# Two of the four early modulation chunks are issued from ScalarE's DMA queue instead of SyncE's

## The chip, the cores and the metric

The kernel runs on all 8 cores of one Trainium2 chip. Every core works alone on one half (128 tokens) of one of the four batch elements, with its own copy of the weights, and no core waits for another. The metric is the device time of the slowest core, in microseconds (us); a kernel's time is the median of its runs.

## What is computed

The reference is one transformer block with modulated layer norms. Cut to what matters here:

```python
mod = (_silu(L0_c) @ L0_wmod).reshape(B, 6, 1, -1)          # c: (4, 512), wmod: (512, 6 * 512)
sa, ca, ga, sb, cb, gb = mod[:, 0], ..., mod[:, 5]
h = _layernorm(x) * (1 + ca) + sa                            # x: (4, 256, 512)
q, k, v = h @ Wq + bq, h @ Wk + bk, h @ Wv + bv              # 512 -> 32 heads x 128; q, k RMS-normalised
x = x + ga * (softmax(q k^T * scale) v @ Wo + bo)
h = _layernorm(x) * (1 + cb) + sb
x = x + gb * (h @ W.T + bias + lora(h))
```

`sa` and `ca`, the shift and the scale of the first layer norm, are the "early" modulation. Nothing of the 32 heads can be computed before them, since `h` needs both.

## The kernel before, in words

The program is written engine by engine. Each engine runs its own list in order and waits on semaphores; nothing is scheduled by a compiler or a planner. SyncE (SP) issues almost all loads, in one hand-written order: `c` (2 KB), the two token tiles of `x` (256 KB each, 128 rows of 2 KB), the four chunks of the early modulation's weights (`load_mod1(0)` to `load_mod1(3)`, 512 KB each, 128 rows of 4 KB, the last one in two halves with a semaphore each), and then the weights of the heads in pairs, `k` and `q` in turn (`load_stream`), 512 KB a pair. The first six items of the head stream go out without a wait; the later ones wait until a buffer is free.

ScalarE (ACT) begins with two small loads on its own queue: `vec` (80 KB: the biases and gains of q, k, v) and `lora_col` (512 bytes). Then it computes the exponential for `silu(c)`, later the square root of the layer norm's variance, and from then on its share of the heads' work.

The front of the kernel runs so:

- VectorE (DVE) finishes `silu`, then takes the statistics of the two `x` tiles as each lands (L483), the variance, the reciprocal root with a Newton step, and writes the normalised `x` as `xn` (L494). Only then does it start on the modulation: for chunks 1, 2 and 3 in turn it weighs the scale half of the chunk (`weigh_scale`, four instructions each, L528 and L533) and copies results out (`modulation1`).
- TensorE (PE) runs 20 warm-up matmuls, then `mod1_columns(0)` on chunk 0 (L792), then the transposes of `xn` (L816), then `mod1_columns(1)`, `(2)`, `(3)`, then the keys of the first two heads (L827), queries (L800) and, from the third head on, keys in three float32r products (L805). It takes them in this order whatever lands first.
- ScalarE turns the transposed `xn` into `h` (`affine`, L331), chunk by chunk of 128 features, as the modulation's columns come.
- `vec` and `lora_col` are first read when DVE has split `h` (`gain`, L544) and when the first keys get their bias.

After the front come 16 pairs of heads of keys and queries (PE without a break), then the values, attention and projection, the feed-forward part and the store.

Of the kernel before, what the change touches and what calls it, by code (L numbers as in the profile page):

```python
# [67 lines left out]
def after(eng, sem, n):  # L68
    if n > 0:
        eng.wait_ge(sem, n)  # L70


def adaln_block(nc, x, c_col, wmod_early, wmod_late, wk, wq, wv, wo, vecs, rows, w_ffn, lora_a_t, lora_b_t, lora_w, out):
    ctx = ExitStack()
    with ctx:
# [3 lines left out]
        def sem(name):  # L79
            return ctx.enter_context(nc.semaphore(name))  # L80
# [47 lines left out]
        mod_w1 = wv_raw[:, :].rearrange("p (i k m) -> p i k m", i=KT, k=KT)  # L128
# [35 lines left out]
        mod1_in = [sem(f"mod1_in{i}") for i in range(KT)]  # L164
# [50 lines left out]
        @block.sync  # L215
        def _(sp):
            def load_mod1(i):
                if i + 1 < KT:
                    sp.dma_start(mod_w1[:, i], wmod_early[i]).then_inc(mod1_in[i], 16)  # L219
                    return  # L220
                sp.dma_start(mod_w1[:, i, 0:KT // 2], wmod_early[i, :, 0:KT // 2]).then_inc(mod1_in[i], 16)
                sp.dma_start(mod_w1[:, i, KT // 2:], wmod_early[i, :, KT // 2:]).then_inc(mod1_last_in, 16)

            def load_stream(i):

                j, p = STREAM_ORDER[i]
                if i >= RAW:
                    held, m = STREAM_ORDER[i - RAW]
                    if held == "k" and m:
                        sp.wait_ge(w_lo_done, 2 * m)  # L230
                    elif held == "k":
                        sp.wait_ge(k_mm, 1)
                    else:
                        sp.wait_ge(q_mm, m + 1)
                src = (wq if j == "q" else wk)[p]
                if (j, p) in BY_HEAD:
                    for n in range(2):
                        sp.dma_start(raw_pair[:, i % RAW, n], src[:, n]).then_inc(head_in[p][n], 16)  # L238
                else:
                    sp.dma_start(raw_pair[:, i % RAW], src).then_inc(raw_in[i % RAW], 16)  # L240

            def load_wv(c):
                if c < WV_SLOTS:
                    sp.wait_ge(mod1_mm, KT)
                else:
                    sp.wait_ge(wv_lo, c - WV_SLOTS + 1)
                sp.dma_start(raw_chunk[:, c % WV_SLOTS], wv[c // KT, :, c % KT]).then_inc(wv_in[c % WV_SLOTS], 16)

            def load_wo(n):
                after(sp, wo_mm, n - WO_RAW + 1)  # L250
                sp.dma_start(wo_raw[:, n % WO_RAW], wo[n * HD:(n + 1) * HD, :]).then_inc(wo_in[n % WO_RAW], 16)

            def load_mod2(m):

                if m == 2:
                    sp.wait_ge(mod2_weighed, KT - 1)
                sp.dma_start(mod_stage[STAGE[m]], wmod_late[m]).then_inc(mod2_in[m], 16)

            sp.dma_start(c_sb[:, :], c_col).then_inc(c_in, 16)
            for t in range(TT):  # L260
                sp.dma_start(x_sb[:, t, :], x[t * P:(t + 1) * P, :]).then_inc(x_in[t], 16)
            load_mod1(0)
            load_mod1(1)
            load_mod1(2)
            load_mod1(3)
            load_stream(0)
            load_stream(1)
            load_stream(2)
            load_stream(3)
            for i in range(4, STREAM):  # L270
                load_stream(i)
                if i >= STREAM // 4 and i % 2 and i // 2 - STREAM // 8 < WV_SLOTS:
                    load_wv(i // 2 - STREAM // 8)
                if i >= STREAM - WO_RAW:
                    load_wo(i - STREAM + WO_RAW)
            sp.dma_start(row_bc[:, :, :], rows.rearrange("(o a) d -> o a d", o=1).to_broadcast([P, 2, D])).then_inc(rows_in, 16)
            sp.wait_ge(q_mm, PAIRS)
            sp.wait_ge(w_lo_done, H - 2)
            load_mod2(0)
            for c in range(WV_SLOTS, WV_SLOTS + LEAD):  # L280
                load_wv(c)
            for n in range(H):
                if n + WV_SLOTS + LEAD < CHUNKS:
                    load_wv(n + WV_SLOTS + LEAD)
                if n in MOD_LOAD:
                    load_mod2(MOD_LOAD[n])
                if n == 3 * HPG:
                    sp.dma_start(ffn, w_ffn).then_inc(ffn_in, 16)
                if n == 3 * HPG + 3:
                    sp.dma_start(lora_a, lora_a_t).then_inc(lora_in, 16)  # L290
                    sp.dma_start(lora_b, lora_b_t).then_inc(lora_in, 16)
                if n + WO_RAW < H:
                    load_wo(n + WO_RAW)
            for j, cols in enumerate(PIECES):
                sp.wait_ge(out_ready, j + 1)
                sp.dma_start(out[:, cols], result[:, cols]).then_inc(stored, 16)
            sp.wait_ge(stored, 16 * len(PIECES))
# [9 lines left out]

        @block.scalar
        def _(act):
            act.dma_start(vec[:, :, :], vecs).then_inc(small_in, 16)  # L310
            act.dma_start(lora_col[:, 0:1], lora_w).then_inc(small_in, 16)
            act.wait_ge(const_ready, 1)
# [768 lines left out]
```

## Time and profile before

| | us |
|---|---|
| median of 3 runs | 222.85 (222.42 to 223.77) |
| the profiled execution's own time | 222.45 |
| span of its slowest core, first to last instruction | 220.6 |
| around the span in that execution | 1.85 |
| spans of the 8 cores | 218.6 to 220.6 |
| PE busy, slowest core | 213.3 (97%) |
| DVE busy, ACT busy | 147.8 (67%), 112.2 (51%) |

All times below count from the start of a core's span. Instructions of SP, and the DMA issues of ACT, are marked SPq and ACTq; an issue is short, and what it moves lands later. An idle time in square brackets is that of the engine just before the row's instruction, with what ended it. Several instructions of a line that follow each other are one row, with their count. PE's float32 matmuls show as two records each.

### The profile page before, as it was taken

What the parts mean: (1) busy time and instruction counts of PE and PEld (TensorE: products, weight loads), DVE (VectorE), ACT (ScalarE), POOL (GpSimd) and SP (SyncE); (2) the same over time, 40 slices, a digit from 0 to 9 for tenths busy, and PEclk for the clock granted to TensorE, in tenths of its full rate; (3) what the DMA queues carried; (4) which work ended last, traced back from release to release, by engine and by line L of the source; (5) the groups of instructions that cost most, each with busy time, mean ns of one, the idle gap of its engine ahead of it and who ended that gap; (6) DMA issues with size and microseconds to landing.
All of it is one profiled execution on the core that took longest, in us unless ns stands there. A gap on an engine that the chain in (4) does not pass through costs nothing.

```text
span 220.6 us, 3978 instructions; the slowest of 8 cores (218.6 to 220.6 us)
## 1 busy us (share of the span) xinstructions
PE 213.3 (97%) x1348; PEld 181.9 (82%) x1348; DVE 147.8 (67%) x389; ACT 112.2 (51%) x257; POOL 0.9 (0%) x8
## 2 busy tenths in 40 slices
PE   6799999999999999999999999999999999999985
PEld 6789999999999999997877767677777777775865
DVE  0586577784838599847667596687758567756551
ACT  5023545533334564635875666576747476455430
POOL 1000000000000000000000000000000000000000
DMA  3999999999998992077338947997898332233001
GB/s 89 308 310 324 288 255 319 258 220 292 258 303 258 306 316 111 3 234 241 48 95 159 316 150 234 234 277 209 153 369 217 122 97 55 91 95 118 27 0 48
DMA packets 17155, 43.07 MB, mean 195 GB/s; under 512 B 2160, under 2 KB 2672, under 8 KB 16496
## 3 DMA queue, kind: packets, MB, share of 16 engines
q1 hardware_dynamic: 16848, 42.74, 67.1%
q8 instruction: 11, 0.18, 0.4%
q10 hardware_dynamic: 288, 0.08, 0.2%
q14 instruction: 8, 0.07, 0.1%
HBM read 42.55 MB, written 0.26 MB: 194 GB/s over the span
## 4 chain that ended last, share of the span: by engine, by line
PE 76%; DMA 10%; SPq 4%; DVE 3%; issue 3%; ACT 2%; DVEq 0%; ACTq 0%
PE bank L860 20%; PE bank L805 15%; PE bank L916 11%; DMA w_raw<-wk 10%; PE bank L800 8%; PE bank L886 6%; PE bank L908 6%; PE bank L898 3%; PE bank L1010 2%; SPq L238 1%; PE bank L949 1%; DVE w_lo L514 1%; PE bank L923 1%; ACT w_hi L322 1%; SPq L219 1%
## 5 line engine op out<-in xcount | busy, mean ns | idle before, releaser
L860 PE MATMUL bank<-w_hi,hcat 128*128 128x512 f32 x128 | 45.3, 434 | 0.0
L805 PE MATMUL bank<-hcat,w_hi 128*128 128x256 f32 x240 | 44.8, 287 | 0.2 <-DVE w_lo L514 0.2
L805 PEld LDWEIGHTS bank<-hcat,w_hi 128*128 128x128 f32 x240 | 37.2, 191 | 0.6 <-issue 0.3
L805 PE MATMUL bank<-hcat,w_lo 128*128 128x256 f32 x120 | 33.9, 283 | 0.0
L800 PE MATMUL bank<-h,w_raw 128*128 128x128 f32 x256 | 31.0, 275 | 0.0
L800 PEld LDWEIGHTS bank<-h,w_raw 128*128 128x128 f32 x256 | 30.0, 192 | 0.1
L916 PE MATMUL bank<-wo_raw,oT 128*128 128x512 f32 x58 | 29.7, 594 | 0.0
L860 PEld LDWEIGHTS bank<-w_hi,hcat 128*128 128x128 f32 x128 | 23.8, 189 | 4.7 <-DVE v L644 0.4
L630 DVE CUSTOM_DVE_ANT_0 work<-bank,rk 128x256 f32<-128x256 f32 x32 | 13.6, 424 | 20.2 <-PE bank L886 18.9
L514 DVE TENSOR_TENSOR w_lo<-w_raw,w_hi 128x1024 fp32r<-128x1024 f32 x14 | 17.1, 1221 | 13.9 <-ACT w_hi L322 13.9
L322 ACT ACTIVATE w_hi<-w_raw 128x1024 fp32r<-128x1024 f32 x14 | 14.8, 1058 | 20.8 <-issue 19.2
L860 PE MATMUL bank<-w_lo,hcat 128*128 128x512 f32 x64 | 25.2, 394 | 0.0
L407 ACT ACTIVATE work<-bank 128x256 f32<-128x256 f32 x32 | 12.3, 384 | 22.7 <-PE bank L898 22.6
L401 ACT ACTIVATE work<-work,negmax,rms 128x256 f32<-128x256 f32 x32 | 19.2, 600 | 8.8 <-DVE negmax L633 8.7
L805 PEld LDWEIGHTS bank<-hcat,w_lo 128*128 128x128 f32 x120 | 22.9, 191 | 0.0
L578 DVE TENSOR_TENSOR w_lo<-wv_raw,w_hi 128x512 fp32r<-128x512 f32 x32 | 21.8, 684 | 0.4 <-ACT w_hi L358 0.4
L898 PEld LDWEIGHTS bank<-ident,work 128*128 128x128 f32 x64 | 8.6, 143 | 15.8 <-issue 11.2
L908 PEld LDWEIGHTS bank<-work,v 128*128 128x128 f32 x128 | 18.9, 190 | 3.0 <-issue 0.7
L908 PE MATMUL bank<-work,v 128*128 128x128 f32 x128 | 19.6, 275 | 0.3 <-ACT oT L413 0.3
L358 ACT ACTIVATE w_hi<-wv_raw 128x512 fp32r<-128x512 f32 x32 | 19.5, 622 | 0.0
L886 PE MATMUL bank<-kT,qT 128*128 128x256 f32 x64 | 19.0, 382 | 0.0
L349 ACT ACTIVATE work<-kT 128x512 f32<-128x512 f32 x15 | 9.4, 625 | 14.8 <-DVE kT L554 14.8
(139 smaller groups left out, 274.8 us busy)
## 6 DMA issues: line engine op xcount, KB each, us to landing
w_raw<-wq SPq DMA_DIRECT2D x16, 512.0 KB, 7.9
wv_raw<-wv SPq DMA_DIRECT2D x32, 256.0 KB, 7.6
wo_raw<-wo SPq DMA_DIRECT2D x32, 256.0 KB, 4.6
w_raw<-wk SPq DMA_DIRECT2D x14, 512.0 KB, 8.8
w_raw<-wmod_late SPq DMA_DIRECT2D x2, 1024.0 KB, 7.5
v<-wmod_late SPq DMA_DIRECT2D x2, 1024.0 KB, 9.1
wv_raw<-wmod_early SPq DMA_DIRECT2D x3, 512.0 KB, 8.4
w_raw<-wk SPq DMA_DIRECT2D x4, 256.0 KB, 11.3
```

Of the source, the lines that this page charges most:

```text
L322: nc.scalar.activation(hi_pair[:, p % SPLIT], raw_pair[:, SLOT["k", p]], ACT.Copy).then_inc(w_hi_done, 2)
L358: nc.scalar.activation(hi_chunk[:, c % WV_SLOTS], raw_chunk[:, c % WV_SLOTS], ACT.Copy).then_inc(wv_hi, 1)
L401: nc.scalar.activation(prob[n % PROBS], scaled[n % 2], ACT.Exp, scale=rms[:, 4, 0:1], bias=negmax[:, n % 2:n % 2 + 1], accum_out=rowsum[:, ...
L514: nc.vector.tensor_tensor(lo_pair[:, p % SPLIT], raw_pair[:, SLOT["k", p]], hi_pair[:, p % SPLIT].bitcast(F32), ALU.subtract).then_inc(w_l ...
L578: nc.vector.tensor_tensor(lo_chunk[:, s], raw_chunk[:, s], hi_chunk[:, s].bitcast(F32), ALU.subtract).then_inc(wv_lo, 1)
L800: return mm(q_place(n), raw_pair[:, SLOT["q", n // 2], n % 2, k, :], h[:, k, 0:OWN], start=k == 0, stop=k == KT - 1)
L805: last = mm(k_place(n), lhs[:, s, n % 2, k, :], hcat[:, k, rhs], start=k == 0 and i == 0, stop=k == KT - 1 and i == 2)
L860: last = mm(v_bank[t][:, :], hcat[:, k, lhs], rhs[:, s], start=k == 0 and i == 0, stop=k == KT - 1 and i == 2)
L886: mm(s_bank[n % 2][:, 0:S], qT[:, n], kT[:, n], start=True, stop=True).then_inc(s_mm, 1)
L898: last = nc.tensor.transpose(t_bank[n % 2][:, k * P:(k + 1) * P], prob[n % PROBS][:, k * P:(k + 1) * P], ident[:])
L908: last = mm(o_place(n), v[:, n // HPG, k, n % HPG * HD:(n % HPG + 1) * HD], pT[n % 2][:, k, :], start=k == 0, stop=k == TT - 1)
L916: mm(sum_bank[:, :], oT[:, n % 2], wo_raw[:, n % WO_RAW], start=n == 0, stop=n == GATED_WO - 1).then_inc(wo_mm, 1)
```

## The change

Chunks 0 and 1 of the early modulation's weights are no longer issued by SP after `x`, but by ACT as its first two instructions, ahead of `vec` and `lora_col`. SP goes from `x` straight on to chunk 2. Destinations, semaphores, sizes and every reader stay as they were.

```diff
             for t in range(TT):
                 sp.dma_start(x_sb[:, t, :], x[t * P:(t + 1) * P, :]).then_inc(x_in[t], 16)
-            load_mod1(0)
-            load_mod1(1)
             load_mod1(2)
             load_mod1(3)
             load_stream(0)
...
         @block.scalar
         def _(act):
+            for i in range(2):
+                act.dma_start(mod_w1[:, i], wmod_early[i]).then_inc(mod1_in[i], 16)
             act.dma_start(vec[:, :, :], vecs).then_inc(small_in, 16)
             act.dma_start(lora_col[:, 0:1], lora_w).then_inc(small_in, 16)
             act.wait_ge(const_ready, 1)
```

## Rows read from the trace of the kernel before

**Rows 1.** The list of cores: span and mean granted TensorE clock.

```profile
core 4: 220.0 us, clock 1.000
core 5: 220.6 us, clock 1.000
core 7: 218.6 us, clock 1.000
```

**Rows 2.** Stretches of core 5: length, each engine's busy time, clock, DMA share, GB/s.

```profile
28.00:93.00 65.00, 64.78 (x549) 64.28 (x548) 48.69 (x81) 31.66 (x60) 0.00 (x0) 1.00 0.83 244
93.00:140.00 47.00, 46.95 (x235) 36.28 (x234) 32.17 (x104) 29.02 (x75) 0.00 (x0) 1.00 0.67 190
```

**Rows 3.** The chain that ended last, core 5: start, duration, what.

```profile
10.41 15.32 DMA w_raw<-wk
```

**Rows 4.** Timeline of core 5, 0 to 30: start, duration, engine, line, operation, idle before.

```profile
0.74 0.41 ACTq L310 DMA_DIRECT2D vec<-vecs  x1
...
1.17 0.89 SPq L261 DMA_DIRECT2D x_sb<-x  x2
1.18 0.45 ACTq L311 DMA_DIRECT2D lora_col<-lora_w  x1
...
2.10 2.19 SPq L219 DMA_DIRECT2D wv_raw<-wmod_early  x3
...
3.06 0.19 ACT L315 ACTIVATE silu<-c_sb 128x4 f32<-128x4 f32 x1
3.27 1.28 ACT L317 ACT_TABLE_LOAD   x1
...
3.70 0.16 DVE L479 TENSOR_TENSOR silu<-silu,c_sb 128x4 f32<-128x4 f32 x1
...
8.03 0.69 DVE L483 BATCH_NORM_STATS2 stats<-x_sb 128x6 f32<-128x512 f32 x1 [1.83 <-DMA x_sb<-x]
...
9.48 2.02 PE L792 MATMUL bank<-silu,wv_raw 128*128 128x128 f32 x16 [1.40 <-DMA wv_raw<-wmod_early]
...
11.46 0.28 DVE L528 TENSOR_SCALAR work<-wv_raw,silu 128x128 f32<-128x128 f32 x1
...
11.60 1.09 PE L816 MATMUL bank<-ident,early 128*128 128x128 f32 x8
...
16.29 3.67 PE L827 MATMUL bank<-h,w_raw 128*128 128x256 f32 x16
...
19.28 0.18 DVE L544 TENSOR_TENSOR gain<-vec 128x32 f32<-128x32 f32 x1
...
28.25 0.30 PEld L805 LDWEIGHTS bank<-hcat,w_hi 128*128 128x128 f32 x2 [0.25 <-DVE w_lo L514]
```

**Rows 5.** The same view of core 7.

```profile
6.01 0.69 DVE L483 BATCH_NORM_STATS2 stats<-x_sb 128x6 f32<-128x512 f32 x1 [1.14 <-DMA x_sb<-x]
...
15.27 3.67 PE L827 MATMUL bank<-h,w_raw 128*128 128x256 f32 x16
```

**Rows 6.** The same view of core 4.

```profile
13.21 0.29 DVE L528 TENSOR_SCALAR work<-wv_raw,silu 128x128 f32<-128x128 f32 x1 [1.20 <-DMA wv_raw<-wmod_early]
...
16.41 3.67 PE L827 MATMUL bank<-h,w_raw 128*128 128x256 f32 x16
```

**Rows 7.** Stretches of core 5 in the first 9 us, columns as in group 2.

```profile
2.50:4.50 2.00, 2.00 (x11) 2.00 (x11) 0.51 (x3) 1.97 (x4) 0.00 (x0) 1.00 0.36 80
...
6.00:9.00 3.00, 2.08 (x19) 1.89 (x17) 1.13 (x4) 0.00 (x0) 0.00 (x0) 1.00 0.99 309
```

**Rows 8.** DMA queues, core 7, 2.5 to 3.5: SP's is q1, ACT's q10; packets, MB, share.

```profile
q1 hardware_dynamic: 130, 0.24, 173.0%
q10 hardware_dynamic: 119, 0.00, 6.7%
```

**Rows 9.** Line L219 of core 5: SP's issues of chunks 0 to 2, and their landings.

```profile
L219 SPq DMA_DIRECT2D wv_raw<-wmod_early x3: 429/429/1247, 2.1 to 3.0; - x3
...
DMA to landing us min/median/max: 7.2/8.4/10.0
```

## The prediction

> **What bounds the kernel now.** I read the list of cores first: the slowest, core 5, has a span of 220.6 us, the fastest shown 218.6, all at a granted clock of 1.000, the 2.4 GHz level [rows 1]. The stretches come next: from 28 to 93 us PE is busy for 64.78 of 65.00 us and from 93 to 140 for 46.95 of 47.00 [rows 2]. So from the first key products on, PE is the bound, and a core's span is, almost one for one, the moment at which PE starts on the keys (L827) plus a constant. The rows agree: core 7 starts them at 15.27 [rows 5], core 4 at 16.41 [rows 6], core 5 at 16.29 [rows 4], and the spans are 218.6, 220.0 and 220.6, with core 5 losing a little more later. What the change is worth is thus read from the first 16 us, and on the cores that start last.
>
> The timelines say what ends last there, and it differs by core. On core 5 DVE waits 1.83 us for the second tile of `x`, until 8.03 [rows 4]. From there everything follows: DVE starts weighing chunk 1 at 11.46 without a wait for a DMA, PE transposes from 11.60, and the keys start at 16.29 [rows 4]. That is 8.26 us from the landing of `x` to the keys: 3.43 us of layer norm and 4.83 us of weighing and column sums. On core 7 `x` is there at 6.01 [rows 5]; the same 8.26 us would give 14.27, the keys start at 15.27, so that there a chunk, not `x`, was late. On core 4 DVE waits 1.20 us for chunk 2, until 13.21, and the keys follow 3.20 us later [rows 6]. So the slowest core is set by `x`, the next one by chunk 2, which stays in SP's queue; chunks 0 and 1, which move, are the limit on neither.
>
> The chain of core 5 shows something else: the load of key weights issued at 10.41 lands 15.32 us later, at 25.73 [rows 3], and PE loses 0.25 us to it at 28.25 [rows 4]. A start of the keys up to 0.25 us later is absorbed there.
>
> The traffic behind it has two phases. Between 2.5 and 4.5 us core 5 moves 80 GB/s at a DMA share of 0.36, from 6 to 9 us 309 GB/s at 0.99 [rows 7]. In the first phase 0.16 MB went where 0.62 MB could have gone; 0.46 MB is 1.5 us of the later rate. I don't know from the rows what holds the engines then; it isn't the issuing, since SP has issued three chunks within 2.19 us from 2.10 on [rows 4].
>
> **The change part by part.**
>
> ACT's issues. ACT issues two more transfers first. SP's issues of the same chunks take 0.429 us at the median and 1.247 at worst [rows 9], so ACT's exponential moves from 3.06 to about 3.9, and to at most 5.6. Its `silu` product, ready at 3.86 [rows 4], comes at 4.7 (at most 6.4). It is read by chunk 0's products, which start at 9.48, and stands ahead of the statistics on DVE; the second statistics start at 8.03 on core 5 and 6.01 on core 7 [rows 4, 5]. The table load of 1.28 us for the square root moves from 3.27 to 4.1 and ends at 5.4 (at most 7.1), and the root cannot be wanted before those statistics are done. Cost 0 at the likely end; without that cover it would be 0.86 us. The issues of the two queues don't slow each other in the rows: `lora_col` took 0.45 us beside `x`'s 0.89 for two [rows 4], and a chunk alone 0.43 [rows 9]. The Trainium skill (Perfetto Trace Analysis, DMA Instruction — HWDGE) says that the descriptor generator is shared by the issuing sequencers and locked for one of them; by that, ACT's two issues could hold up `x` by about one issue, an estimate of +0.4 us on this sum, which the rows just named don't bear out.
>
> `vec` and `lora_col` go out about 0.86 us later and land behind two chunks. They are first read at 19.28 [rows 4], 8 us after even the old landing of chunk 1 (2.57 + 8.4 = 10.97, from rows 9 and the issues 0.47 apart). Cost 0.
>
> SP's order. SP saves two issues, 0.94 us, so everything from chunk 2 on is queued that much earlier. But the key load issued at 10.41 lands only at 25.73 [rows 3]: it waits for the bytes ahead of it, whose number doesn't change. Worth 0 unless the engines start to be full earlier.
>
> Chunks 0 and 1 themselves are issued at 0.74 and about 1.2 instead of 2.10 and 2.57, 1.4 us sooner. Earlier landing has no reader: PE's 2.02 us on chunk 0 end at 11.50 where the transposes of `xn` start at 11.60 anyway [rows 4], and chunk 1 is weighed only after `xn`. Gain 0 on a core set by `x`.
>
> What `x` pays. Today `x` shares the engines with nothing but small vectors. Core 7 shows how sharing goes: from 2.5 to 3.5 us SP's queue moved 130 packets and ACT's 119, although these were a few bytes each and those `x` rows [rows 8]. The queues take turns, packet by packet. After the change the packets taking turns with `x`'s rows of 2 KB are chunk rows of 4 KB. The second tile's 128 rows then let about 128 chunk rows pass, 0.52 MB more, which at 309 GB/s is 1.7 us. Against that stands the empty phase: with two full queues up to 1.5 us of it could be filled; the rows show neither end, so I take half, 0.75 us. Net, `x` lands about 0.95 us later on the slowest core. Bounds: nothing or a small gain if the turns cost nothing; and 10.97 - 8.03 = 2.94 us if both chunks pass entirely and nothing is filled, since `x` would land no later than all these bytes land now.
>
> Sum: +0.95 for `x`, -0.25 absorbed at 28.25, 0 for the rest: +0.7 us. On the profiled execution's 222.45 that is 223.15; its time is 0.4 below the median of the runs, 222.85, so I add it there: about 223.6. PE would idle about 1 us longer ahead of the transposes; it idled 1.40 us before 9.48 already [rows 4] at an unchanged clock, so I price no loss of clock.
>
> **The rivals.**
>
> A, the forecast: `x` is delayed by taking turns, +0.05 to +1.75 us, 222.9 to 224.6, centre 223.6. For it: rows 8, and that the slowest core is set by `x`. Against it: 0.36 of the engines' time used in the empty phase, so that the second queue might run in the gaps.
>
> B, faster: the second queue fills the empty phase, `x` comes no later, and everything behind, chunk 2 too, comes earlier. Place: the first 4.5 us; it decides if more than about 0.4 MB of the chunks is moved by then beside `x`. On core 5 `x` could gain up to 2 us (core 7's 6.01), but then core 4's chunk 2 rules: 16.41 less at most 1.5. At most -1.4 us, half of it likely: 222.85 - 0.7 = 222.15. The missing cover for `lora_col`'s many tiny packets speaks for it, since they no longer take turns with `x`.
>
> C, no change: all transfers share the same engines, the order in which `x` lands is unchanged within 0.3 us, and only 0.94 us of SP's issue time is saved, which no one waits for: 222.85. The rows for it are the late landing in rows 3 and the missing reader of chunks 0 and 1. The Trainium skill (DMA: Bandwidth & Descriptors, Issuing engines are not separate DMA queues) has this as a rule: using a second issuing engine saves only the time of issuing, usually small.
>
> D, clearly slower: on the slowest core both chunks go ahead of the second tile, and nothing is filled: `x` lands near 10.97, +2.94 - 0.25 = +2.7 us, 225.55. It decides once `x` lands after about 10.5. Core 5's `x`, already 2 us later than core 7's on the same bytes [rows 4, 5], shows how far a late core can fall.
>
> **How the numbers follow.** A 0.48, B 0.23, C 0.17, D 0.12. The prediction is A's 223.6. The range of 221.8 to 225.1 takes in A, C, nearly all of B and the lower edge of D, and leaves out less than 2 in 10. About 1% (2.2 us) is what a measurement of this kernel can tell from no change. B at its best is -1.4, so faster by over 1% gets only 0.02; slower by over 1% is D, 0.11; within 1% the rest, 0.87.
>
> **What would show it.** In the profile after: ACT's issues of `wmod_early` at 0.74 and 1.2, its exponential near 3.9; the second statistics (L483) on the slowest core near 9 instead of 8.03 (A), at or below 8 (B, C), above 10.5 (D); PE's products on chunk 0 early, and then an idle stretch before the transposes that ends on DVE, not on a DMA; no wait for `vec` at 19 to 21; and L827 8.26 us after the second statistics start wherever `x` rules. A span that moves without L827 moving would show the reasoning wrong, as would a wait for chunk 2 or the key loads that is longer than now.

## The result and the profile after

The changed kernel takes 227.46 us (median of 5 runs; four of them lie between 226.21 and 227.61, with a median of 227.34), the kernel before 222.96 us in the same comparison (5 runs, 222.42 to 224.90). The ratio is 1.0193, with a 95% interval of 1.0151 to 1.0236: 4.3 us slower. Runs in which some cores' mean granted clock lay below 0.9 are left out of ratios and ranges, here one of 248.02 us; on the chip of the last three experiments most runs of either kernel had such cores among 4 to 7, so those three are read from cores 0 to 3. The profiled execution took 227.23 us, with a span of 225.4 us. I had predicted 223.6.

The list of cores of the changed kernel, which answers to [rows 1]:

```profile
core 0: 221.6 us, clock 0.992
...
core 2: 220.2 us, clock 1.000
...
core 5: 225.4 us, clock 0.985
```

Two things differ from before. The cores now lie 5 us apart, and the granted clock, which was 1.000 on every core shown before, is below that on all cores but core 2, which is also the fastest.

The timeline of core 5 answers to [rows 4]. Lines of the changed kernel stand one higher than before (L483 is now L484, L816 L817, L827 L828):

```profile
0.74 0.37 SPq L260 DMA_DIRECT2D c_sb<-c_col  x1
0.74 0.88 ACTq L310 DMA_DIRECT2D wv_raw<-wmod_early  x2
...
1.17 0.89 SPq L262 DMA_DIRECT2D x_sb<-x  x2
...
6.03 0.21 ACT L316 ACTIVATE silu<-c_sb 128x4 f32<-128x4 f32 x1 [1.26 <-DMA c_sb<-c_col]
...
8.75 1.95 PE L793 MATMUL bank<-silu,wv_raw 128*128 128x128 f32 x16
...
10.11 0.69 DVE L484 BATCH_NORM_STATS2 stats<-x_sb 128x6 f32<-128x512 f32 x1 [3.26 <-DMA x_sb<-x]
...
11.72 0.69 DVE L484 BATCH_NORM_STATS2 stats<-x_sb 128x6 f32<-128x512 f32 x1 [0.92 <-DMA x_sb<-x]
...
15.30 1.97 PE L817 MATMUL bank<-ident,early 128*128 128x128 f32 x8 [4.60 <-DVE early L495]
...
22.04 3.67 PE L828 MATMUL bank<-h,w_raw 128*128 128x256 f32 x16
...
25.04 0.18 DVE L545 TENSOR_TENSOR gain<-vec 128x32 f32<-128x32 f32 x1
```

Read it in two steps. First, `x`: DVE waits 3.26 us for the first tile and 0.92 us for the second, until 11.72, where it was 8.03 before: 3.69 us later. Second, what follows `x`: from the second statistics to the keys it took 8.26 us before and takes 10.32 us now, 2.06 us more with the same instructions. The eight transposes last 1.97 us instead of 1.09 [rows 4], and they come after PE had idled 4.60 us. Together that makes the keys 5.75 us late, 22.04 instead of 16.29.

The stretches of core 5 show what happened to PE there (columns as in [rows 2]; the granted clock is the third number from the right):

```profile
10.00:12.00 2.00, 0.70 (x7) 0.50 (x5) 0.97 (x2) 0.00 (x0) 0.00 (x0) 1.00 1.05 335
12.00:14.00 2.00, 0.00 (x0) 0.00 (x0) 1.48 (x8) 0.20 (x1) 0.00 (x0) 0.94 0.93 260
14.00:16.00 2.00, 0.70 (x4) 0.70 (x5) 1.86 (x7) 0.00 (x0) 0.00 (x0) 0.50 1.05 350
16.00:18.00 2.00, 2.00 (x11) 2.00 (x11) 1.86 (x8) 0.57 (x1) 0.00 (x0) 0.50 1.05 306
18.00:20.00 2.00, 2.00 (x11) 2.00 (x11) 0.66 (x4) 0.35 (x1) 0.00 (x0) 0.50 0.92 330
20.00:24.00 4.00, 4.00 (x27) 3.79 (x26) 2.66 (x10) 1.36 (x3) 0.00 (x0) 0.93 0.50 198
```

PE does nothing from 12 to 14 us, the granted clock goes from 1.00 to 0.50, which is the lower level of 1.2 GHz, and it stays there through the transposes and the column sums until after 20 us. DMA is busy until 20 us, at a share of 0.92 to 1.05, with bytes that are wanted later. Of the 4.60 us that PE idles, 3.69 are `x`'s lateness and 0.80 come from chunk 0's products, which end at 10.70 instead of 11.50: being early, they only lengthened the idle stretch.

The span grew by 4.8 us and not by 5.75. Before, core 5's span was the start of its keys plus 204.3 us, where the other cores had 203.3 to 203.9; now it is that plus 203.4 us, about the same as core 2's 203.2 (16.98 and 220.2). So core 5 takes 0.95 us less from its keys on than before: PE is busy there for 199.50 us instead of 200.30, and idle for 3.86 instead of 4.01. What made it slower before, the rows don't show.

### The profile page after: what moved, and what is told of

Read it like the earlier page. It is cut to its first block, busy times and chain, and to the rows that moved or that the text cites. A ratio compares the mean times of both kernels' runs of the same rounds, so it can differ in the third digit from the quotient of the medians.

```text
span 225.4 us, 3978 instructions; the slowest of 8 cores (220.2 to 225.4 us)
## 1 busy us (share of the span) xinstructions
PE 215.2 (95%) x1348; PEld 184.7 (82%) x1348; DVE 148.8 (66%) x389; ACT 113.4 (50%) x257; POOL 0.9 (0%) x8
## 4 chain that ended last, share of the span: by engine, by line
PE 88%; DMA 4%; DVE 4%; issue 1%; ACT 1%; SPq 0%; DVEq 0%; ACTq 0%
PE bank L861 19%; PE bank L806 19%; PE bank L801 13%; PE bank L917 10%; PE bank L887 6%; PE bank L909 6%; DMA x_sb<-x 4%; PE bank L899 3%; PE bank L793 2%; PE bank L1011 2%; PE bank L828 2%; PE bank L950 1%; PE bank L924 1%; PE bank L817 1%; PE bank L933 1%
```

## The experiments

Three theories stood at the start. Theory 1: `x` is late because the chunks' rows go ahead of its own or take turns with them, and PE's clock falls in the longer idle stretch. Theory 2: ACT's own work is late, because two more issues stand ahead of it. Theory 3: a transfer on ACT's queue is slow or harmful in itself. Each run's time is a median; its ratio, with the 95% interval, is to the kernel before on the same chip, whose medians there were 222.77 (first four runs), 222.18 (next four) and 222.55 us (the four after). "In the mean" is the mean over the eight cores of the start of the second statistics, worked out from the row of each core's timeline in the one profiled execution of a run: 6.9 us in the kernel before, 10.3 in the changed one.

**PE kept busy.** The changed kernel, with twelve products of no use issued on PE after those of chunk 0, into a bank that is free then.

```diff
+            for i in range(12):
+                mm(bank[4][:, 0:P], ones[:], ident[:], start=True, stop=True)
```

> The changed kernel with 12 more warm-up matmuls on PE between chunk 0's products and the transposes (about 0.32 us each, 3.8 us in all). Theory 1 (x lands late because the two chunks take turns with it on the DMA engines, and the longer idle of PE then costs it the clock): x lands as late as in the changed kernel (second statistics near 11.7 us on the slowest core), but no core's granted clock falls to 0.50 in the front, x to keys is back at about 8.3 us, and the time is about 2 us below the changed kernel's: 225 to 226, ratio to the kernel before near 1.011. Theory 2 (ACT's own work is late and holds the front): the clock plays no part, 227 to 228. Theory 3 (ACT's queue is slow in itself): no statement on the clock; x as late as before.

It took 225.43 us (225.05 to 226.43), ratio 1.0133 [1.0095, 1.017], with a granted clock of 0.999 or 1.000 on every core of the profiled execution. Core 5's timeline:

```profile
11.49 0.69 DVE L484 BATCH_NORM_STATS2 stats<-x_sb 128x6 f32<-128x512 f32 x1 [1.24 <-DMA x_sb<-x]
...
15.06 1.10 PE L819 MATMUL bank<-ident,early 128*128 128x128 f32 x8 [1.60 <-DVE early L495]
...
19.61 3.67 PE L830 MATMUL bank<-h,w_raw 128*128 128x256 f32 x16
```

`x` is as late as in the changed kernel, but the transposes are back at 1.10 us and the way from `x` to the keys at 8.12 us. So the clock accounts for 227.34 - 225.43 = 1.9 us of the loss by the medians, 1.3 us by the two ratios (1.0193 and 1.0133, each known to about 0.9 us either way); the timeline of core 5 says 2.06. The rest, 2.7 to 3.0 us, stands with `x` late, but not all of it need be `x`: core 6 of this run has the longest span, 223.7 us, though its keys start at 18.36, and there PE is busy for only 64.16 of the 65 us from 28 to 93.

**The chunks first, on SP's queue.** The kernel before, with chunks 0 and 1 issued by SP ahead of `x`. ACT's queue is as before.

```diff
-            for t in range(TT):
-                sp.dma_start(x_sb[:, t, :], x[t * P:(t + 1) * P, :]).then_inc(x_in[t], 16)
             load_mod1(0)
             load_mod1(1)
+            for t in range(TT):
+                sp.dma_start(x_sb[:, t, :], x[t * P:(t + 1) * P, :]).then_inc(x_in[t], 16)
```

> ACT as in the kernel before; SP issues chunks 0 and 1 ahead of the two x tiles, all in its own queue. Theory 1: what counts is how many chunk bytes go before x, not the queue; x lands behind 1 MB of chunks, second statistics at 9.5 to 11.5 us, PE idles 3 us or more ahead of the transposes and loses the clock on several cores: 225.5 to 228. Theory 2 (ACT's lateness): ACT isn't touched, so near 223. Theory 3 (ACT's queue): near 223 to 224, less than half of the loss.

227.69 us, ratio 1.0239 [1.0195, 1.0283]; each core's clock fell, and the second statistics start at 10.85 us in the mean. Core 5's timeline:

```profile
9.82 0.69 DVE L483 BATCH_NORM_STATS2 stats<-x_sb 128x6 f32<-128x512 f32 x1 [0.74 <-DMA x_sb<-x]
...
13.39 1.97 PE L816 MATMUL bank<-ident,early 128*128 128x128 f32 x8 [3.42 <-DVE early L494]
...
20.33 3.67 PE L827 MATMUL bank<-h,w_raw 128*128 128x256 f32 x16
```

The same loss without a chunk on ACT: `x` late, PE idle for 3.42 us, transposes at 1.97 us. Which queue carries the chunks isn't the cause, and neither is ACT's work, which was not touched. The order of the bytes is.

**One chunk only.** The changed kernel, with chunk 1 back on SP.

```diff
+            load_mod1(1)
...
-            for i in range(2):
+            for i in range(1):
```

> The changed kernel with only chunk 0 on ACT's queue, chunk 1 back on SP's behind x. Theory 1: half the bytes take turns with x; x is late by about half as much (second statistics 9 to 10 us on the slowest cores instead of 11.7), the idle of PE is shorter and the clock falls on few cores or none: 224 to 225.5. Theory 2: ACT is late by half: a loss of about half, 225, but with x on time. Theory 3: same direction as theory 1.

225.02 us (223.11 to 225.62), ratio 1.008 [1.0045, 1.0115]. The second statistics start at 8.5 us in the mean, in an execution that was the fastest of the ten. So one chunk of 0.52 MB ahead of `x` costs 1.6 us of landing and two cost 3.4 us. At the 309 GB/s of [rows 7], 0.52 MB is 1.7 us and 1.05 MB 3.4 us: `x` pays for the chunks' bytes in full.

**ACT late, with nothing moved.** The kernel before, with ACT held until the first tile of `x` has landed.

```diff
+            act.wait_ge(x_in[0], 16)
```

> The kernel before, with ACT held until x's first tile has landed (about 4 to 5.7 us) ahead of its first table load, so that silu comes at about 6 to 7.5 us as in the changed kernel or later; no transfer is moved. Theory 1: hidden, 222.5 to 223.6. Theory 2 (ACT's lateness is the cost): 226 or more. Theory 3: 222.5 to 223.6.

222.81 us, ratio 1.0013 [0.9977, 1.0048]. ACT's exponential starts between 4.2 and 5.9 us instead of at 3.06 (4.4 to 6.0 in the changed kernel), and nobody waits for it. Theory 2 falls.

**The chunks on ACT, but late.** The changed kernel, with the two issues moved behind ACT's exponential, to about 3 us.

```diff
-            for i in range(2):
-                act.dma_start(mod_w1[:, i], wmod_early[i]).then_inc(mod1_in[i], 16)
...
+            for i in range(2):
+                act.dma_start(mod_w1[:, i], wmod_early[i]).then_inc(mod1_in[i], 16)
```

> Chunks 0 and 1 on ACT's queue as in the changed kernel, but issued only after vec, lora_col and ACT's exponential, at about 3.3 us instead of 0.74; SP as in the changed kernel. Theory 1: x's first tile is through or nearly, the second takes turns with chunk 0 for part of its rows; x lands 0.5 to 2 us later than in the kernel before, chunk 0 at about 9.5 us: 223.3 to 225.5, clearly below the changed kernel. Theory 3 (ACT's queue is slow in itself): chunk 0 lands later than 11 us and PE waits for it, not for x; 226 or more.

226.46 us, ratio 1.0174 [1.0114, 1.0234], above what theory 1 had expected, and as theory 3 had it for this run. `x` is on time again, but now the chunks are late. The timeline of core 3, the slowest:

```profile
6.98 0.69 DVE L484 BATCH_NORM_STATS2 stats<-x_sb 128x6 f32<-128x512 f32 x1 [0.62 <-DMA x_sb<-x]
...
12.13 2.02 PE L793 MATMUL bank<-silu,wv_raw 128*128 128x128 f32 x16 [2.81 <-DMA wv_raw<-wmod_early]
...
15.08 0.29 DVE L529 TENSOR_SCALAR work<-wv_raw,silu 128x128 f32<-128x128 f32 x1 [4.58 <-DMA wv_raw<-wmod_early]
```

And its DMA queues (packets, MB, share of the engines), from 6 to 8 us and then from 8 to 10 us:

```profile
q1 hardware_dynamic: 261, 0.73, 101.1%
q10 hardware_dynamic: 12, 0.05, 6.0%
...
q10 hardware_dynamic: 109, 0.43, 79.6%
q1 hardware_dynamic: 122, 0.22, 32.2%
```

SP had issued chunks 2 and 3 at 2.11 and 2.58, ACT chunk 0 at 2.86. From 6 to 8 us ACT's queue (q10) moves 12 packets beside SP's 261, from 8 us the two take turns, 109 against 122. So chunk 0 comes behind and then among chunks 2 and 3 and the key weights, which nobody needs yet. The loss has changed its place and kept its kind: an early operand is late because bytes for later go before it. On four other cores, where PE had idled 3.75 to 4.23 us, chunk 0's products then take 3.38 to 3.60 us instead of 2.02. On core 3 more is lost later: from 60 to 93 us PE is busy for 31.70 of 33.00. By itself this run doesn't clear ACT's queue of being slow; the run with the chunks first on SP and the next one do.

**`x` on ACT's queue.** The kernel before, with both tiles of `x` issued first by ACT, so that chunk 0 and the others start on SP at 1.17 us.

```diff
-            for t in range(TT):
-                sp.dma_start(x_sb[:, t, :], x[t * P:(t + 1) * P, :]).then_inc(x_in[t], 16)
...
+            for t in range(TT):
+                act.dma_start(x_sb[:, t, :], x[t * P:(t + 1) * P, :]).then_inc(x_in[t], 16)
```

> The two queues swapped: ACT issues the two x tiles first, SP goes from c straight to chunks 0 to 3. Theory 1: turns are the same with the queues changed; x starts 0.43 us earlier against the chunks than in the changed kernel, and still lands late, second statistics at 9 to 11 us, some cores lose the clock: 224.5 to 227.5. Theory 3: x on ACT's queue is at least as late as the chunks were there; no difference in sign, but vec and lora_col ahead would not matter. If x is on time (8 us or less) and the time near 223, theory 1 is wrong.

222.45 us, ratio 1.0014 [0.9988, 1.004], a miss: I had expected a loss by turns. The first tile's statistics start at 4.74 or 4.75 us on all eight cores, without a wait behind DVE's product for `silu`, so the tile had landed by then; before they started between 4.18 and 5.76. A queue that is slow in itself would have made it late: theory 3 falls. The second tile came at 8.1 us in the mean, 1.1 us later than before. That left two accounts. By time of issue: the tile had been issued 0.43 us ahead of chunk 0, in the changed kernel it was chunk 0 that had this lead. By turns, counted in packets: on SP's queue the 128 small packets of `c` stand ahead of chunk 0, so that `x`'s first tile took its turns with those and only the second with chunk 0's rows.

**The second tile alone on ACT.** The kernel before, with only `x`'s second tile issued first by ACT.

```diff
-            for t in range(TT):
-                sp.dma_start(x_sb[:, t, :], x[t * P:(t + 1) * P, :]).then_inc(x_in[t], 16)
+            sp.dma_start(x_sb[:, 0, :], x[0:P, :]).then_inc(x_in[0], 16)
...
+            act.dma_start(x_sb[:, 1, :], x[P:2 * P, :]).then_inc(x_in[1], 16)
```

> The kernel before with x's second tile issued by ACT ahead of vec and lora_col (0.74 instead of 1.64 us), the first by SP; chunks as before behind the first tile. Theory 1: the tiles take turns with each other, both 2 KB rows, and only the end of the second meets chunk 0; the second statistics come at 7 to 8.5 us on the slowest cores, no clock lost: 222 to 223.5. Theory 2: ACT's exponential is 0.45 us later, hidden.

222.58 us, ratio 1.001 [0.9979, 1.0041]. No difference.

**The small vectors late.** The kernel before, with `vec` and `lora_col` issued only after ACT's square root, so that nothing on ACT's queue meets `x`.

```diff
-            act.dma_start(vec[:, :, :], vecs).then_inc(small_in, 16)
-            act.dma_start(lora_col[:, 0:1], lora_w).then_inc(small_in, 16)
...
+            act.dma_start(vec[:, :, :], vecs).then_inc(small_in, 16)
+            act.dma_start(lora_col[:, 0:1], lora_w).then_inc(small_in, 16)
```

> The kernel before with vec and lora_col issued by ACT only after the square root of the first layer norm, near 8 to 9.5 us, instead of first. Theory 1: their 256 small packets no longer take turns with x's rows; the second statistics on the slowest cores come 0 to 1.5 us sooner, then chunk 2 or chunk 0 rules: 221.5 to 222.8. If x's lateness at the start has another cause, no change: 222.5 to 223.2. If the vectors now come too late for their first readers at 19 us: above 223.5, with a wait there.

222.79 us, ratio 1.0038 [1.0013, 1.0063]. `x` does come sooner, with its second statistics at 6.78 us at the latest instead of 8.03 and at 6.5 in the mean instead of 6.9, but the time doesn't follow; by the ratio it is a little longer. On four of the cores PE now stands ready before the key weights do; core 0's timeline:

```profile
15.49 3.72 PE L827 MATMUL bank<-h,w_raw 128*128 128x256 f32 x16 [0.60 <-DMA w_raw<-wk]
```

**The chunks behind the small vectors.** The changed kernel, with `vec` and `lora_col` issued ahead of the chunks, which go out at 1.66 and about 2.1 us, just behind `x`.

```diff
-            for i in range(2):
-                act.dma_start(mod_w1[:, i], wmod_early[i]).then_inc(mod1_in[i], 16)
             act.dma_start(vec[:, :, :], vecs).then_inc(small_in, 16)
             act.dma_start(lora_col[:, 0:1], lora_w).then_inc(small_in, 16)
+            for i in range(2):
+                act.dma_start(mod_w1[:, i], wmod_early[i]).then_inc(mod1_in[i], 16)
```

> The changed kernel with vec and lora_col ahead of the two chunks on ACT's queue: the chunks are issued at about 1.65 and 2.1 us, after x's first tile (1.17), instead of 0.74 and 1.2. Theory 1a (the transfers issued first go first, and only what is queued behind them takes turns): x's first tile is free again (second tile's statistics at 7.5 to 9 us), chunk 0 takes turns with the second tile only; 222.5 to 224.5, at most half of the loss. Theory 1b (turns alone, whatever the order of issue within a microsecond): x lands nearly as late as in the changed kernel, 10 us or more on the slowest cores: 226 or more.

223.85 us, ratio 1.0057 [1.0024, 1.009]. Two rows of core 6, the slowest:

```profile
5.53 0.69 DVE L484 BATCH_NORM_STATS2 stats<-x_sb 128x6 f32<-128x512 f32 x1 [0.70 <-DMA x_sb<-x]
...
9.31 0.69 DVE L484 BATCH_NORM_STATS2 stats<-x_sb 128x6 f32<-128x512 f32 x1 [3.09 <-DMA x_sb<-x]
```

The first tile is on time; the second shares with a chunk and comes at 8.25 us in the mean, 1.3 us late; the granted clock is 1.000 on every core. With the chunks issued 0.9 us later than in the changed kernel the ratio falls from 1.0193 to 1.0057. Both accounts fit: `x` now has the lead by time of issue, and by turns the 256 packets of the small vectors go with `c` and the first tile. This is the case that my forecast had described: the second tile alone takes turns, and the time rises by about 1 us. The change itself is another case.

**`x` on ACT, the small vectors on SP.** The kernel before, with `x` first on ACT, and `vec` and `lora_col` on SP behind its first key weights.

```diff
-            for t in range(TT):
-                sp.dma_start(x_sb[:, t, :], x[t * P:(t + 1) * P, :]).then_inc(x_in[t], 16)
...
+            sp.dma_start(vec[:, :, :], vecs).then_inc(small_in, 16)
+            sp.dma_start(lora_col[:, 0:1], lora_w).then_inc(small_in, 16)
...
-            act.dma_start(vec[:, :, :], vecs).then_inc(small_in, 16)
-            act.dma_start(lora_col[:, 0:1], lora_w).then_inc(small_in, 16)
+            for t in range(TT):
+                act.dma_start(x_sb[:, t, :], x[t * P:(t + 1) * P, :]).then_inc(x_in[t], 16)
```

> A version meant to beat both: both x tiles on ACT's queue from 0.74 on, SP goes from c to the chunks, and vec and lora_col go on SP's queue behind the first key weights, so that their small packets take turns with nothing. Theory 1a: x's second tile lands at 7.5 to 8.5 us on all cores, the chunks a little earlier than in the kernel before, vec near 16 us ahead of its reader at 19; 221.3 to 222.8. If vec comes too late: a wait at L544 and 223 or more.

222.35 us, ratio 1.0002 [0.9978, 1.0027]. As with `x` on ACT: the second tile comes at 8.2 us in the mean, and the time doesn't move.

**A short warm-up.** The kernel before, with 4 rounds of PE's warm-up products instead of 20, so that PE idles before chunk 0's products while `x` is on time.

```diff
-WARM, WARM_TAIL = 20, 5
+WARM, WARM_TAIL = 4, 5
```

> The kernel before with 4 instead of 20 warm-up matmuls, no transfer touched: PE idles from about 3 us to chunk 0's products at 8.5 to 10 us. It measures the clock's part by itself. Theory 1: on most cores the granted clock is at 0.50 in some of the stretch from 9 to 16 us, x to keys grows from 8.3 by 1 to 2.5 us with x on time: 223.8 to 225.5. If PE's idle has nothing to do with the clock: 222 to 223.

223.51 us (223.27 to 225.09), ratio 1.0033 [0.9999, 1.0067], less than I had expected. Core 1's timeline:

```profile
9.87 3.75 PE L792 MATMUL bank<-silu,wv_raw 128*128 128x128 f32 x16 [6.11 <-DMA wv_raw<-wmod_early]
...
18.30 3.67 PE L827 MATMUL bank<-h,w_raw 128*128 128x256 f32 x16
```

After 6.11 us without work the sixteen products take 3.75 us, against 2.02 us in [rows 4], although `x` was on time. So an idle PE runs slowly afterwards without any change in the transfers. The price here is 0.7 to 1.0 us (by the ratio and by the medians), with an interval that just takes in no change. (The granted clock of this run is listed as 1.000 on every core, against these durations; here the durations are what I go by.)

**`x` on both queues, the small vectors on SP.** The kernel before, with `x`'s second tile first on ACT and the small vectors behind SP's first key weights.

```diff
-            for t in range(TT):
-                sp.dma_start(x_sb[:, t, :], x[t * P:(t + 1) * P, :]).then_inc(x_in[t], 16)
+            sp.dma_start(x_sb[:, 0, :], x[0:P, :]).then_inc(x_in[0], 16)
...
+            sp.dma_start(vec[:, :, :], vecs).then_inc(small_in, 16)
+            sp.dma_start(lora_col[:, 0:1], lora_w).then_inc(small_in, 16)
...
-            act.dma_start(vec[:, :, :], vecs).then_inc(small_in, 16)
-            act.dma_start(lora_col[:, 0:1], lora_w).then_inc(small_in, 16)
+            act.dma_start(x_sb[:, 1, :], x[P:2 * P, :]).then_inc(x_in[1], 16)
```

> As the version with x on ACT's queue, but with only the second x tile on ACT (issued at 0.74) and the first on SP ahead of the chunks; vec and lora_col on SP behind the first key weights. Theory 1a: both tiles start at once, second statistics at 6 to 7.5 us, then chunk 1 or 2 rules as on the cores of the kernel before that were set by a chunk: 221.3 to 222.8.

222.34 us, ratio 0.9987 [0.9957, 1.0016]. `x` is early on every core, and chunks 1 and 2 are what the weighing waits for, by 0.5 to 1.8 us. No order that I tried up to here beats the kernel before by more than the measurement can tell: `x`, the chunks and the first key weights share the same bytes per microsecond, and whichever is favoured hands its wait to another.

**Three runs to tell turns from time of issue.** What is compared here are the spans of cores 0 to 3: 24 spans of each kernel (6 executions) against 28 of the kernel before, whose mean there is 219.6 us. The landings are the starts of the second statistics, as means of these four cores (kernel before 6.75 us, changed kernel 10.1, chunks behind the small vectors 8.4).

*Small packets ahead of `x`.* The run with the chunks behind the small vectors, and `c` loaded once more, to a place that nobody reads, between `c` and `x` on SP.

```diff
             sp.dma_start(c_sb[:, :], c_col).then_inc(c_in, 16)
+            sp.dma_start(c_dup[:, :], c_col).then_inc(dup_in, 16)
...
+            sp.wait_ge(dup_in, 16)
```

> The chunks on ACT behind vec and lora_col, as in the run that took 223.85 us (ratio 1.0057), with one thing added: SP loads c a second time, 2 KB in 128 small packets, to a place that nobody reads, between c and x. Account by turns: each queue moves its packets in its own order and the two queues swap packet for packet, so that position in the queue decides and a small packet counts as much as a large one. Then c meets vec, the second c meets lora_col, x's first tile meets chunk 0 and its second tile chunk 1: the first tile about 1.7 us later than in that run, the second statistics at 9.8 to 10.8 us in the mean instead of 8.25, PE idle long enough that the clock falls on most cores, 226 to 228 us. Account by time of issue: x's tiles go out at about 1.6 and 2.05, still level with or ahead of chunk 0 (1.66) and chunk 1 (2.1), so x keeps its place: second statistics at 8.3 to 9 us, 223.7 to 224.8 us.

The spans are 222.6 us in the mean, 3.0 us longer than before, and the clock is below 1.000 on three of the four cores. Core 2's timeline:

```profile
1.64 0.90 SPq L265 DMA_DIRECT2D x_sb<-x  x2
1.66 0.94 ACTq L316 DMA_DIRECT2D wv_raw<-wmod_early  x2
...
8.80 0.69 DVE L488 BATCH_NORM_STATS2 stats<-x_sb 128x6 f32<-128x512 f32 x1 [3.97 <-DMA x_sb<-x]
...
11.10 0.69 DVE L488 BATCH_NORM_STATS2 stats<-x_sb 128x6 f32<-128x512 f32 x1 [1.61 <-DMA x_sb<-x]
...
14.67 1.97 PE L821 MATMUL bank<-ident,early 128*128 128x128 f32 x8 [3.16 <-DVE early L499]
```

`x` was issued level with the chunks, 1.64 and 1.66, and its second tile is at 10.1 us in the mean, as late as in the changed kernel. From 6 to 8 us core 2's queues moved 86 packets (SP's, q1) and 102 (ACT's, q10):

```profile
q10 hardware_dynamic: 102, 0.37, 60.7%
q1 hardware_dynamic: 86, 0.15, 28.5%
```

The account by time of issue, with 8.3 to 9 us, falls; that by turns had 9.8 to 10.8.

*`c` on ACT.* The changed kernel, with the load of `c` moved from SP, ahead of `x`, to ACT, ahead of chunk 0.

```diff
-            sp.dma_start(c_sb[:, :], c_col).then_inc(c_in, 16)
...
+            act.dma_start(c_sb[:, :], c_col).then_inc(c_in, 16)
             for i in range(2):
```

> The changed kernel, with c (2 KB, 128 small packets) issued by ACT ahead of chunk 0 instead of by SP ahead of x. Account by turns: x's first tile meets c's small packets and passes, its second tile meets chunk 0 only: second statistics at 7.8 to 8.6 us in the mean instead of 10.3, clock at or near 1.000, 222.5 to 224.3 us. Account by time of issue: x goes out at 0.74 and 1.17, chunk 0 at 1.17, so this too expects x early, 222.5 to 224.3. An account by bytes alone, in which two chunks cost x what they weigh wherever they stand, expects the changed kernel's 226.5 to 227.6.

The spans are 220.3 us in the mean, 0.7 us longer than before, and `x`'s second tile is at 7.6 us instead of 10.1. So 2 KB in the other place give back 2.5 us of landing with both chunks where the change put them. The 0.7 us that is left is known to about 0.6 either way; part of it is a wait for chunk 1, as on core 0:

```profile
12.17 0.29 DVE L529 TENSOR_SCALAR work<-wv_raw,silu 128x128 f32<-128x128 f32 x1 [1.33 <-DMA wv_raw<-wmod_early]
```

*The control.* The kernel before, with the same second load of `c`, and no chunk on ACT.

```diff
             sp.dma_start(c_sb[:, :], c_col).then_inc(c_in, 16)
+            sp.dma_start(c_dup[:, :], c_col).then_inc(dup_in, 16)
...
+            sp.wait_ge(dup_in, 16)
```

> The kernel before, with the same second load of c between c and x on SP's queue, and the chunks left on SP. It is the control: there is no chunk on ACT's queue that x could meet. Account by turns: the second c meets lora_col and x meets nothing, x at most 0.5 us later by its later issue, 222.2 to 223.6 us. If the added load is harmful in itself, by its packets or by its issue, it shows here too: 224 us and more.

The spans are 219.6 us in the mean, as before. The second tile is at 7.4 us, 0.65 us later, which nothing in the span shows. The added load by itself costs nothing; it costs when chunks stand on the other queue.

Set side by side, the account by turns orders the runs. `c`, each of the small vectors, each tile of `x` and each chunk is 128 rows, one packet a row; by this account the queues swap one for one:

| run | beside `c` | beside tile 0 | beside tile 1 | chunks passed by tile 1's end, by this count | second statistics, mean |
|---|---|---|---|---|---|
| before | `vec` | `lora_col` | nothing | 0 | 6.9 |
| one chunk only | chunk 0 | `vec` | `lora_col` | 1 | 8.5 |
| chunks behind the small vectors | `vec` | `lora_col` | chunk 0 | 1 | 8.25 |
| `x` on ACT | tile 0 | `c` | chunk 0 | 1 | 8.1 |
| changed kernel | chunk 0 | chunk 1 | `vec` | 2 | 10.3 |
| small packets ahead of `x` | `vec` | chunk 0 | chunk 1 | 2 | 10.1 |

With `c` on ACT it is one chunk and 7.6 us. No chunk, one or two: 6.9, 7.6 to 8.5, and 10.1 to 10.3 us.

The traces' packet records say how far the count holds. Rows of the moved chunks that started before `x`'s last row, over the eight cores: 254 to 256 in the changed kernel, 128 with one chunk, 191 to 236 with the small packets ahead of `x`, 88 to 153 with the chunks behind the small vectors, 93 to 156 with `c` on ACT; with `x` on ACT, 162 to 207 rows of chunks on SP's queue, more than the 128 of the table. So the count by turns gives the order of the runs, and the rows only roughly.

## Why the prediction was wrong, point by point

**What bounds the kernel.** Right. The span is still the start of the keys plus a constant, 203.4 us on core 5 and 203.2 on core 2, and the loss lies in the first 22 us.

**ACT's issues, `vec` and `lora_col`, SP's order, the earlier chunks.** Cost 0 each, and so it was. The exponential came even later than my worst case, 6.03 instead of 5.6: the table load ahead of it started 1.61 us later than before, since the issue of `lora_col` took 1.10 us instead of 0.45, and then ACT waited 1.26 us for `c_sb`, whose load had taken its turns with the chunk's rows. Nobody waited for it, as the run with ACT held back shows. `x` was issued at 1.17 as before; the 0.4 us estimated for a hold-up of its issue did not come. `gain` reads `vec` at 25.04 without a wait. Chunk 0's products started at 8.75, 0.73 us sooner than before, and gained nothing, as foreseen.

**What `x` pays.** Here the working failed first. The step was "The second tile's 128 rows then let about 128 chunk rows pass, 0.52 MB more". In fact 254 to 256 of the two chunks' 256 rows had started before `x`'s last row on every core, 68 to 101 of them before its first. The queues of core 5 show it, SP's as q1 and ACT's as q10, one pair for each of the stretches 2 to 4.5, 4.5 to 6, 6 to 8 and 8 to 10 us:

```profile
q10 hardware_dynamic: 105, 0.40, 52.3%
q1 hardware_dynamic: 145, 0.02, 13.8%
...
q10 hardware_dynamic: 53, 0.20, 60.9%
q1 hardware_dynamic: 70, 0.13, 32.6%
...
q10 hardware_dynamic: 100, 0.37, 50.0%
q1 hardware_dynamic: 98, 0.18, 30.6%
...
q1 hardware_dynamic: 178, 0.49, 64.9%
q10 hardware_dynamic: 175, 0.14, 32.8%
```

Until 4.5 us ACT's queue moves 105 packets of 0.40 MB and SP's 145 of 0.02 MB: these are mostly the 128 small packets of `c`, ahead of `x` on SP's queue, and each takes its turn with a whole row of chunk 0. From 6 to 8 us it is 98 against 100, `x`'s rows of 2 KB and the chunks' of 4 KB. By 10 us ACT's queue has moved 0.40 + 0.20 + 0.37 + 0.14 = 1.11 MB, nearly all of both chunks' 1.05 MB and some of `vec`, and the second tile is still not complete. I had read [rows 8] rightly for turns, packet by packet, and then counted only the second tile's packets: I let `c` and the first tile pass free, though theirs count as much. The term that I put at +0.95 us measured +3.69 us on core 5, above even my upper bound of 2.94. That bound took it that nothing but the chunks could go ahead of `x`; 92 rows of chunk 2, which stands behind `x` on the same queue, also started before its last row there.

The Trainium skill (DMA: Bandwidth & Descriptors, Queues, rings and completion order) says that each DMA engine goes round between the queues that it has work for, a packet from each. The trace agrees, with the 98 and 100 packets of 2 and 4 KB; and by the landings in the table packets of 16 bytes count about as much.

**The empty phase.** The size was about right, though half was only a guess between two ends: from 2.5 to 4.5 us core 5 now moves 207 GB/s where it moved 80 [rows 7], that is 0.41 MB for 0.16 MB, worth 0.8 us at 309 GB/s, and I had taken 0.75 us. But the bytes that went there were the chunk's, not `x`'s.

**The clock.** The second step that failed: "so I price no loss of clock". I compared an idle stretch of 1 us more with the 1.40 us of [rows 4]. With `x` 3.69 us late, PE idled 4.60 us ahead of the transposes, the granted clock fell to 0.50, and the way from `x` to the keys took 2.06 us more. With PE kept busy 1.3 to 1.9 us of the time came back. The measured sum on core 5 is then 3.69 + 2.06 = 5.75 us at the keys, less the 0.95 us of the section on the result: +4.8 us, as the profiled execution has it, 227.23 against 222.45. My absorbed term of 0.25 us rested on a misread row: at 28.25 [rows 4] it is PEld, the weight loads that overlap PE, that idles for 0.25 us, while PE itself idles for 0.22 us in all from 28 to 93 [rows 2]. That something was won back there, and more than I had taken off, is luck.

**The rivals.** The forecast's place was the right one, the landing of `x`, but its mechanism as I worked it out covers only the run with the chunks behind the small vectors (+1.3 us). The rival with a chance of 0.12, both chunks ahead of the second tile, is what happened, 1.9 us above its 225.55: it had the landing 0.75 us too early and no price for the clock. The rule by which issuing from a second engine saves only the time of issuing stood behind the rival of no change. The Trainium skill (DMA: Bandwidth & Descriptors, Issuing engines are not separate DMA queues) says that transfers interleave on the same engines whoever issues them. The run with the chunks first on SP's queue bears that part out, with 227.69 us against 227.46. That the time of issuing is all that changes, it does not bear out: the new order of the bytes cost 4.3 us in the changed kernel.

**What stays open.** What lies between a transfer's issue and its first rows: with the chunks late on ACT, chunk 0 was issued at 2.86 and has moved next to nothing until after 7 us, which turns alone don't explain. Why `x` came 2 to 3 us later on cores 1, 3 and 5 (second statistics at 10.95, 11.61, 11.72) than on 0, 2 and 4 (8.99, 8.87, 8.98): on the late three 59 to 92 rows of chunk 2 started before `x`'s last row, on the others 22 to 35, and its last row was through 0.9 to 1.4 us before DVE's wait ended, on the others 0.4; what holds single rows and the end of a transfer back so, the records don't say. And what exactly makes the clock fall: it isn't the length of the idle stretch alone, as two cores of the changed kernel show. Core 0's clock fell:

```profile
12.57 1.97 PE L817 MATMUL bank<-ident,early 128*128 128x128 f32 x8 [2.65 <-DVE early L495]
```

Core 2's, after a slightly longer one, didn't:

```profile
12.44 1.09 PE L817 MATMUL bank<-ident,early 128*128 128x128 f32 x8 [2.80 <-DVE early L495]
```

## What to carry to other kernels

When a load moves to another queue, write down the two queues side by side, packet against packet, and count what passes until the critical tile is complete: here the rows of the other queue that met packets of `c` or `x` were paid by `x`, 1.6 us for one chunk and 3.4 us for two. A load of 2 KB in many small packets ahead of the critical one is then as bad as a large one, so give the critical tile the first place on its queue and put small packets, not bulk rows, beside it; moving the 2 KB of `c` away from there gave back 2.5 us of landing. And when a delay is priced, price also what PE does after the longer idle stretch; here that added 2.06 us to 3.69.

## What the runs showed of the hardware

- Two queues that both have packets moved about as many packets each, not as many bytes: 98 and 100 packets were 0.18 and 0.37 MB. The queue with the smaller rows gets the smaller share of the bytes; while `c`'s 128 packets of 16 bytes stood ahead of `x` in the changed kernel, 68 to 101 chunk rows, 0.28 to 0.41 MB, started before `x`'s first row.
- Small packets cost by themselves, too, if less. With `vec` and `lora_col` out of the way the latest second tile of `x` came 1.25 us sooner, and 0.4 us in the mean of the cores, though they are 80 KB and 0.5 KB.
- A list of granted clocks can read 1.000 while products run slowly: 3.75 us for sixteen in the short warm-up, 2.02 us before. Compare the durations of the same row as well.
